# First batch of a graph attention kernel: another order of k, q, v and scores, the norm on ScalarE, the first packs over DRAM

## The edit

x1 of the first element is normalised on ScalarE as `z * rstd + shift`, with `shift = -mean * rstd` from GpSimd. The last tile of layer 0 has its statistics taken from PSUM, and its scale, bias and relu are done on VectorE in two operations, while ScalarE does the other three. The order is k0 q0 v0 v1 v2, the four scores of step 0, v3 k1 q1. The packs of k0 and q0 go over DRAM: each half is written once and read twice, k0 on the SyncE queue and q0 on the GpSimd queue.

```diff
-FIRST = (("v", 0), ("v", 1), ("k", 0), ("q", 0), ("v", 2), ("v", 3), ("k", 1), ("q", 1))
+FIRST = (("k", 0), ("q", 0), ("v", 0), ("v", 1), ("v", 2), ("v", 3), ("k", 1), ("q", 1))
+FIRST_SCORES = 5
...
+    first_dram = {m: nc.dram_tensor(f"first_{m}", [2, P, N], F32).ap() for m in "kq"}
...
-            pack("k", 0, 0)
+            for half, split in ((0, stage_hi["k"]), (1, stage_lo["k"])):
+                sp.wait_ge(split, 1)
+                sp.dma_start(first_dram["k"][half], f32(stage["k"][half][:, :])).then_inc(first_kept["k"][half], 16)
+            for half in range(2):
+                sp.wait_ge(first_kept["k"][half], 16)
+                for part in (half, half + 2):
+                    sp.dma_start(f32(kp[part * HD:(part + 1) * HD, 0, :, :]).rearrange("p j n -> p (j n)"),
+                                 first_dram["k"][half]).then_inc(packed["k"], 16)
...
             for t in range(NT):
-                layer_norm_rstd(0, 0, t, y_mv, y_eps, y_rstd)
-            for half, split, parts in ((0, stage_hi["q"], (1, 0)), (1, stage_lo["q"], (3, 2))):
+                need(pool, x1_done, t - 1)
+                layer_norm_rstd(0, 0, t, y_mv, y_eps, first_rstd)
+                pool.wait_ge(first_rstd, t + 1)
+                nc.gpsimd.tensor_scalar(shift[:, t:t + 1], mv_ln[:, 0, t % 2, 0:1], rstd[:, 0, t % 2, 0:1], -1.0,
+                                        ALU.mult, ALU.mult).then_inc(y_rstd, 1)
+            for half, split in ((0, stage_hi["q"]), (1, stage_lo["q"])):
                 pool.wait_ge(split, 1)
-                for part in parts:
+                pool.dma_start(first_dram["q"][half], f32(stage["q"][half][:, :])).then_inc(first_kept["q"][half], 16)
+            for half in range(2):
+                pool.wait_ge(first_kept["q"][half], 16)
+                for part in (2 * half, 2 * half + 1):
                     pool.dma_start(f32(qp[part * HD:(part + 1) * HD, 0, :, :]).rearrange("p j n -> p (j n)"),
-                                   f32(stage["q"][half][:, :])).then_inc(packed_q0, 16)
+                                   first_dram["q"][half]).then_inc(packed_q0, 16)
...
-                pe.wait_ge(yT_relu, NT * b + NT)
+                pe.wait_ge(yT_relu, NT * b + NT - 1)
+                pe.wait_ge(last_relu, 1)
...
+            for t in range(NT):
+                x1_transpose(0, t, first_xT_bank[t])
             for n, (kind, i) in enumerate(FIRST):
-                if n < 2:
-                    for t in (2 * n, 2 * n + 1):
-                        x1_transpose(0, t, first_xT_bank[t])
...
                 dense(kind, 0, i, range(NT), dense_bank[n % 2])
-            scores(0, 0, (0, 1, 2))
-            scores(0, 0, (3,))
+                if n == FIRST_SCORES - 1:
+                    scores(0, 0, (0, 1, 2))
+                    scores(0, 0, (3,))
...
-            copy_outT(B - 1)
+            copy_outT(B - 1, range(NT - 1))
+            act.wait_ge(outT_st, NT * B)
+            copy_outT(B - 1, (NT - 1,))
...
+            def first_x1_norm(t):
+                act.wait_ge(y_rstd, t + 1)
+                tile = x1_tile(0, t)
+                nc.scalar.activation(z[:, tile, :], z[:, tile, :], ACT.Identity, bias=shift[:, t:t + 1],
+                                     scale=rstd[:, 0, t % 2, 0:1]).then_inc(x1_done, 1)
...
-            for t in range(NT):
-                xT_high(0, t, first_xT_bank[t])
-            for n, (kind, i) in enumerate(FIRST):
+            first_x1_norm(0)
+            for t in range(1, NT):
+                first_x1_norm(t)
+                xT_high(0, t - 1, first_xT_bank[t - 1])
+            xT_high(0, NT - 1, first_xT_bank[NT - 1])
+            for n, (kind, i) in enumerate(FIRST[:FIRST_SCORES]):
                 dense_out(kind, i, dense_bank[n % 2], 0, 0)
             for j in range(J):
                 exp(0, 0, j)
+            for n, (kind, i) in enumerate(FIRST[FIRST_SCORES:], FIRST_SCORES):
+                dense_out(kind, i, dense_bank[n % 2], 0, 0)
...
-                out_stats(B - 1, t)
+                out_stats(B - 1, t, out_bank[t % 2][:, :])
...
+            last_y = v[:, 0, NT - 1, :]
+            dve.wait_ge(yT_in, 16)
+            dve.wait_ge(bn_first, 2)
+            nc.vector.tensor_scalar(last_y, last_y, bn_scale[:, 0, NT - 1:NT], bn_bias[:, 0, NT - 1:NT],
+                                    ALU.mult, ALU.add).then_inc(last_scaled, 1)
+            dve.wait_ge(last_scaled, 1)
+            nc.vector.tensor_scalar(last_y, last_y, 0.0, None, ALU.max).then_inc(last_relu, 1)
...
             for t in range(NT):
+                need(dve, y_rstd, t - 1)
                 add_y(0, t, first_y_bank[t])
                 x1_stats(0, t)
-                if t > 0:
-                    x1_norm(0, t - 1)
-                if t > 1:
-                    xT_low(0, t - 2, first_xT_bank[t - 2])
-            x1_norm(0, NT - 1)
-            for t in (NT - 2, NT - 1):
+            for t in range(NT):
                 xT_low(0, t, first_xT_bank[t])
+            for n in (0, 1):
+                stage_low(*FIRST[n], dense_bank[n % 2], 0)
             fill_batches()
-            for n, (kind, i) in enumerate(FIRST):
-                if kind != "v":
-                    stage_low(kind, i, dense_bank[n % 2], 0)
             bias_and_max(0, 0, (0, 1, 2))
             bias_and_max(0, 0, (3,))
             negate_max(0, 0)
+            for n in (-2, -1):
+                stage_low(*FIRST[n], dense_bank[n % 2], 0)
```

More of the change, by code:

```diff
@@ L211, in gnn_program @@
             rstd = sb(l1, "rstd", [P, 2, 2, 1])
+            shift = sb(l1, "shift", [P, NT])
         consts_made = sem("consts_made")
@@ L270, in gnn_program @@
         packed_q0 = sem("packed_q0")
+        first_rstd = sem("first_rstd")
+        first_kept = {m: [sem(f"first_{m}{half}") for half in range(2)] for m in "kq"}
+        last_scaled = sem("last_scaled")
+        last_relu = sem("last_relu")
         v_done = sem("v_done")
@@ L937, in oT_high @@
                 copy(oT[0][:, g, :], recip[:, :]).then_inc(oT_hi, 1)
[L939 to L942, removed]
-            layer0_over(act)
-            for t in range(NT):
-                xT_high(0, t, first_xT_bank[t])
-            for n, (kind, i) in enumerate(FIRST):
+            def first_x1_norm(t):
[3 more added lines that the diff above has]
+                                     scale=rstd[:, 0, t % 2, 0:1]).then_inc(x1_done, 1)
+            act.wait_ge(bn_first, 1)
+            for t in range(NT - 1):
+                relu_yT(0, t, 0)
+            layer0_over(act)
+            first_x1_norm(0)
[4 more added lines that the diff above has]
+            for n, (kind, i) in enumerate(FIRST[:FIRST_SCORES]):
                 dense_out(kind, i, dense_bank[n % 2], 0, 0)
@@ L1057, in z_low, with out_stats @@
                     low(zT[1][:, t, :], z_bank[t][:, :], zT[0][:, t, :]).then_inc(z_lo, 1)
-            def out_stats(b, t):
-                dve.wait_ge(outT_sb, NT * b + t + 1)
-                nc.vector.bn_stats(st_bn[:, t, :], outT[:, t, :]).then_inc(outT_st, 1)
+            def out_stats(b, t, src=None):
+                if src is None:
+                    dve.wait_ge(outT_sb, NT * b + t + 1)
+                    src = outT[:, t, :]
+                else:
+                    dve.wait_ge(outT_ps, NT * b + t + 1)
+                nc.vector.bn_stats(st_bn[:, t, :], src).then_inc(outT_st, 1)
                 wait_apart(dve, outT_st, NT * b + t + 1)
```

## What the kernel has to compute

```python
W = expert_w[top1]                      # one of 4 experts for each b
out = adj @ (x @ W)                     # [16, 512, 512]
y = relu((out - mean[top1]) * rsqrt(var[top1] + eps) * gamma + beta)   # moments over all b of an expert
x = layernorm(x + y)                    # "x1" in the kernel
q, k, v = split_heads(x @ Wq.T), split_heads(x @ Wk.T), split_heads(x @ Wv.T)   # 16 heads of 32
a = q @ k.T * D ** -0.5 + 2 * adj
o = softmax(a) @ v                      # rows of a that are all zero give 0
x = layernorm(x + o @ Wo.T)
```

## Where the time went without the edit

| what | value |
|---|---|
| median of 3 runs | 2186.14 us |
| the profiled execution: its own time, its span | 2183.86 us, 2182.1 us |
| busy: TensorE, VectorE, ScalarE, GpSimd | 96%, 76%, 71%, 12% |
| mean granted TensorE clock | 0.992 |
| last product of layer 0 ends | 382.8 us |
| granted clock, 385 to 395, 395 to 405, 405 to 425 us | 0.65, 0.67, 1.00 |
| granted clock, 425 to 435, 435 to 445 us | 0.53, 0.96 |
| TensorE idle before the first scores (start 428.6 us) | 6.3 us |
| TensorE idle before the first y transpose (389.8 us) | 7.0 us |
| scores of step 1 start | 432.4 us |
| rate of all DMA while the packs run, about 412 to 444 us | 119 to 134 GB/s, mostly |
| rate of all DMA about 445 to 448 us | 408, 405 GB/s |

### One profiled run, no edit

How to read it: one execution, slowest core, us unless ns; L and a number is a source line. 1 busy time by engine, 2 the same in 40 slices (tenths; PEclk the granted TensorE clock), 3 DMA queues, 4 the chain that set the end, 5 groups by cost and what they waited for, 6 DMA issues and landing times.

```text
span 2182.1 us, 42732 instructions
## 1 busy us (share of the span) xinstructions
PE 2097.5 (96%) x14435; PEld 1667.3 (76%) x14435; DVE 1649.9 (76%) x4559; ACT 1546.9 (71%) x3501; POOL 262.4 (12%) x664
## 2 busy tenths in 40 slices
PE   6999999689999999999999999999999999999996
PEld 5778888567777777777777777777777777777774
DVE  5887888476868686868686868686868686868676
ACT  3544444287878787878787878787878787878774
POOL 0000000110202020202020202020202020202011
PEclk9999999799999999999999999999999999999999
DMA  6444354587777777777777777777877777777761
GB/s 242 155 157 159 115 173 135 81 144 135 132 140 131 140 132 140 131 140 133 140 132 139 133 141 130 142 132 138 136 139 132 139 133 138 137 146 124 139 97 45
DMA packets 148756, 297.21 MB, mean 136 GB/s; under 512 B 14514, under 2 KB 14546, under 8 KB 148434
## 3 DMA queue, kind: packets, MB, share of 16 engines
q1 hardware_dynamic: 136914, 255.92, 63.5%
q0 software_dynamic: 11648, 38.81, 6.2%
HBM read 110.12 MB, written 50.33 MB: 74 GB/s over the span
## 4 chain that ended last, share of the span: by engine, by line
PE 66%; DVE 10%; ACT 9%; DMA 3%; issue 3%; SPq 0%; POOL 0%; DVEq 0%; ACTq 0%; POOLq 0%
PE bank L647 23%; PE bank L691 13%; PE bank L678 10%; PE bank L663 8%; PE bank L584 5%; PE bank L567 5%; ACT prob L920 4%; DMA qp<-stage_q 3%; ACT probT L818 3%; DVE prob L1261 3%; DVE st_ln L1219 1%; DVE z L1234 1%; DVE probT L1275 1%; DVE z L1226 1%; DVE recip L1292 1%
## 5 line engine op out<-in xcount | busy, mean ns | idle before, releaser
L920 ACT ACTIVATE prob<-prob,neg_max 128x512 f32<-128x512 f32 x1024 | 731.4, 723 | 16.1 <-DVE neg_max L1270 14.0
L1261 DVE CUSTOM_DVE_ANT_0 prob<-bank,adj_sb 128x512 f32<-128x512 f32 x1024 | 657.9, 685 | 93.0 <-PE bank L663 90.9
L818 ACT ACTIVATE probT<-bank 128x512 f32<-128x512 f32 x824 | 457.1, 594 | 327.4 <-PE bank L691 325.8
L691 PE MATMUL bank<-ident,prob 128*128 128x128 f32 x4096 | 541.6, 274 | 3.3 <-ACT probT L818 3.1
L691 PEld LDWEIGHTS bank<-ident,prob 128*128 128x128 f32 x4096 | 466.3, 140 | 100.2 <-issue 44.9
L663 PE MATMUL bank<-kp,qp 128*128 128x512 f32 x1024 | 348.2, 421 | 19.3 <-DVE row_max L1261 9.4
L1275 DVE COPY probT<-bank 128x512 f32<-128x512 f32 x200 | 136.0, 683 | 160.1 <-PE bank L691 160.1
L678 PE MATMUL bank<-probT,v 128*32 128x256 f32 x4096 | 247.6, 382 | 4.1 <-DVE probT L1275 3.3
L663 PEld LDWEIGHTS bank<-kp,qp 128*128 128x128 f32 x1024 | 176.3, 190 | 58.7 <-DVE row_max L1261 21.8
L647 PE MATMUL bank<-wvT,xT 128*128 128x512 f32 x768 | 198.2, 401 | 6.5 <-DVE xT L999 6.5
L920 ACT ACTIVATION_READ_ACCUMULATOR prob<-prob,neg_max 128x1 f32 x1024 | 204.1, 199 | 0.0
(11 more groups left out here) (127 smaller groups left out, 2051.7 us busy)
## 6 DMA issues: line engine op xcount, KB each, us to landing
kp<-stage_k SPq DMA_DIRECT2D x256, 256.0 KB, 7.1
qp<-stage_q SPq DMA_DIRECT2D x252, 256.0 KB, 9.5
x_raw<-in_x_dram SPq DMA_DIRECT2D x16, 1024.0 KB, 7.6
adj_raw<-in_adj_t_dram SPq DMA_DIRECT2D x16, 1024.0 KB, 9.7
outT_spill<-outT SPq DMA_DIRECT2D x16, 1024.0 KB, 5.2
v<-outT_spill SPq DMA_DIRECT2D x16, 1024.0 KB, 15.6
adj_sb<-in_adj_dram SPq DMA_DIRECT2D x64, 256.0 KB, 9.8
z<-in_x_dram POOLq DMA_DIRECT2D x64, 256.0 KB, 4.6
```

What stands on the lines that cost most here:

```text
L691: ins = nc.tensor.transpose(t_bank[j % 2][:, mt * P:(mt + 1) * P], prob[:, s % 2, j, mt * P:(mt + 1) * P], ident[:, :])
L818: return nc.scalar.activation(dst, src, ACT.Copy, scale=scale)
L920: nc.scalar.activation(prob[:, s % 2, j, :], prob[:, s % 2, j, :], ACT.Exp, scale=2.0, bias=neg_max[:, s % 2, j:j + 1], accum_out=row_sum[ ...
L1261: nc.vector.tensor_tensor_reduce(prob[:, s % 2, j, :], s_bank[j][:, :], adj_sb[:, t, :], 1.0, LOWEST, ALU.add, ALU.max, row_max[:, g % 2, ...
```

## A guess before measuring

Two chains were taken to bound the start of layer 1: norm and transposes before the dense products, then packs before the scores (14.37 us). Earlier second scores, warmer clock and finished exponentials summed to about 3 us gained: 2183 us, range 2177.5 to 2189.

## Timing with the edit

About level: a run takes 0.49% more time than it did.

The changed kernel takes 2196.21 us, the median of 7 runs (2192.16 to 2201.17), beside 2186.0 us for the kernel before (2184.92 to 2187.47): the ratio is 1.0049, with a 95% interval of 1.0038 to 1.006. It is about 10 us slower.

A forecast was written before the change was run, and what follows sets the result against it.

The forecast's parts named there:

- The relu and the statistics from PSUM: Start of layer 1's first batch: split relu removes a 0.73 us activation; start at 388.8 us, transposes beginning at 389.79 before.
- The norm on ScalarE, k0 first: Ahead of the dense products: k0 starts near 401.3 us, q0 ends near 409.2, over 2 us sooner.
- The packs of k0 and q0: Before step 0's scores: two 5.1 us DRAM transfers in a row give scores near 420.5 us instead of 428.6.
- The strongest way named for a slower end: Packs: 32-partition destination limits them to about 125 GB/s; scores near 427 us, time 2191; slower by over 0.2%: chance 0.12.
- A lost clock: TensorE before step 0's scores: a clock lost in the 3 us gap would take about 2 us back.
- The second scores: Step 1's scores, behind v3, k1 and q1: near 430.5 us, against 432.4 before.
- The warmer clock and the finished exponentials: Around step 1's scores: a warmer clock and exponentials already done add 1 to 2 us of gain.
- The step that failed: Behind layer 1's first batch: fifteen batches, TensorE 96% busy, stay untouched, so only the first steps' shift counts.
- the products of k1 and q1 behind the scores: Between the scores of steps 0 and 1: v3, k1 and q1 together take 8.2 us.

## Review

### Why the prediction was wrong

**The main cause.** The change puts the scores of step 0 before the products v3, k1 and q1. k1 and q1 are therefore packed later (a pack is the DMA that lays a part of k or q out for the scores): their packs are issued at 433.8 and 436.6 us instead of 420.8 and 429.2, while the DMA engines stand idle from 425 to 435 us. These packs go from SBUF to SBUF at some 125 GB/s and fill the DMA engines; ScalarE waits 2.6 us for k1's before it can stage k2, and 2.4 us for the 1 MB load of the next element queued behind them, and holds up TensorE both times. That the new order costs the time is shown from both sides. Moving the scores alone, in the kernel before, makes it slower by 12 us (2199.57 beside 2187.39 us). Putting v3, k1 and q1 back before the scores, with all the rest of the change kept, makes it 2184.47 us, slightly faster than the kernel before (ratio 0.9989). That most of it goes through the DMA is shown by a third kernel: with the order kept but the load issued first and k1 and q1 packed over DRAM, 7 of the 10 us come back (ratio 1.0014 instead of 1.0049), and of the 9.7 us lost behind the first transposes of the exponentials 0.8 are left in its trace.

**The relu and the statistics from PSUM: right.** They were to start the transposes of y 1 us sooner. Measured from the end of layer 0 they start after 6.04 instead of 7.04 us.

**The norm on ScalarE, k0 first: right.** k0 was to start at 401.3 us, 18.5 us after the end of layer 0, and q0 to be over 2 us sooner. k0 starts 18.5 us after it, and q0 ends 2.0 us sooner.

**The packs of k0 and q0: right in kind, too small in size.** The scores were forecast for 420.5 us, 37.7 us after layer 0; they start after 41.1. Two transfers of 5.1 us were counted, read from loads of the same size in the kernel before. Measured are 6.0 us for the write and 5.5 for the last read, and 1.8 us between them in which GpSimd takes up the completion and issues the reads one after the other. 3.4 us of the gain were not there. The strongest way named for a slower end, that the 32 destination partitions hold the packs to 125 GB/s, did not happen: reads from DRAM into the same 32 partitions landed 4.6 us after issue, where a pack over SBUF took 9 to 12 us (medians), and the DMA engines moved up to 366 GB/s while writes and reads ran together. A lost clock was priced at 2 us for a gap of 3 us before the scores; the gap was 6.2 us, and v3 behind it took 3.42 us where the products behind it took 2.88.

**The second scores: the sum was mis-sized.** They were forecast 2 us sooner than before and come 2.4 us later; 3.4 of these 4.4 us are the late scores of step 0. The warmer clock and the finished exponentials, counted as a gain of 1 to 2 us, were real: at the first transposes of the exponentials only 1.0 us of the 2.4 is left.

**The step that failed.** The prediction said that the batches behind are untouched, "so only a shift of the first steps counts", and it ended its sum at the second scores. It counted the products of k1 and q1 behind the scores (8.2 us), but not that their packs, and all that is queued behind these, move with them: this term stood at nothing, and it measured 9.7 us. In the traces +1.0 us at the first transposes of the exponentials becomes +3.5 over the wait for k1's packs, +5.1 over the slow stretch behind it, +8.1 over the wait for the load and +10.7 over the slow stretch behind that. Just over half of the 9.7 us is idle time of TensorE (2.80 us instead of 0.25, and 3.56 instead of 1.06); the rest is matmuls at the lower clock: the window from 445 to 455 us has a granted clock of 0.68 where the kernel before has 1.00, and the same 32 matmuls take 3.64 instead of 1.93 us.

**Why the packs' wait was worth less than it looked.** The profile before shows TensorE idle for 6.3 us before the first scores. But the DMA engines were full in this gap, with packs that the next steps needed. With only the packs of k0 and q0 put over DRAM the kernel took 2186.6 us, ratio 1.0001: q0's last read, which shared the engines with k1's packs, then took 7.6 us.

The Trainium skill, SBUF — State Buffer, "Summary: rules for kernel authors", gives 436 GB/s for transfers within SBUF and about 358 GB/s for those with HBM. The traces differ for these packs: about 121 GB/s over SBUF (409 to 429 us of the kernel before, DMA engines full), 405 GB/s a little later (445 to 449 us), when what was left was the write of x1 to DRAM and the load from it. Each of these packs goes to 32 partitions. The measurement decides.

The load was not slow by itself: issued before the packs of k1 and q1, it landed in 9.8 us and cost ScalarE no wait. The Trainium skill, DMA: Bandwidth & Descriptors, "Queues, rings and completion order", says that on each DMA engine the descriptors of one issuing queue are consumed in the order of the ring. The trace agrees: the load, on the queue of the packs, behind 2 MB of them and 1 MB of x1, took 20.7 us to land.

**The price of the order itself.** It was hidden by what the rest of the change gained. With the order kept, the wait for the load gone and that for k1's packs down to 1.0 us, the ratio is 1.0014; with the old order and the rest of the change it is 0.9989, a difference of some 5 us. In the traces it stands ahead of the first transposes of the exponentials, which start 56.7 us after layer 0 in the one and 50.2 in the other. TensorE is idle for 7.4 us before the scores in the one, since the products that could fill this wait stand behind them, and v3 behind it runs at the lower clock; with the old order there was no such wait.

**What stays open.** How these 5 us divide between the idle time, the clock and the load, which also delays q0's packs by about 1 us, was not tested. The seven executions of the kernel after lie 9 us apart, the seven before beside them within 2.6. A part of this may be the clock behind the first scores: v3's product took 3.42 us in the traced execution and 4.15 to 4.76 in those of three variants with the same order, where the idle time before it was 6.6 to 7.6 us instead of 6.2; it was not traced from run to run. Why packs within SBUF move at a third of the rate that writes and reads over DRAM reached was not tried.

### What to carry to other kernels

When an operation is moved behind another, follow each thing that it feeds, its DMA above all: a transfer that starts later ends later, and everything in its queue with it, even if the engine that was moved looks better off. An idle stretch of the bottleneck engine is only free time if the DMA engines are free in it too; look at their share in the window before you shorten it. And count the clock behind each new wait of TensorE: here idle times of 2.8 and 3.6 us were followed by slow matmuls that cost 1.6 and 2.6 us more. Last, carry a forecast to a point where both kernels do the same work in step again; this one stopped some 30 us short of it.

### What the runs showed of the hardware

- The rate of full DMA engines depended on the way: about 121 GB/s for packs from SBUF to 32 partitions of SBUF, up to 366 GB/s when halves were written to DRAM and read back into the same partitions (writes and reads together).
- On the GpSimd queue a chain of write and read of 256 KB cost more than two landings: 6.0 and 5.5 us, and 1.8 us between for the completion and the issues.
- After TensorE had been idle for 2.80 us, at 444.3 us, with gaps of 0.24 and 0.33 us behind it, its clock was at the lower of its two levels (1.2 GHz) by 450.6 us: the product with v took 3.64 us there, 1.93 at 2.4 GHz. With an idle time of 1.20 us in the same place it stayed at 2.4 GHz.
- The normalisation of 128x512 values took 0.52 us on VectorE and 0.81 us on ScalarE. Still the last one ended 1.0 us sooner, counted from the first transpose of y (9.8 us behind it instead of 10.8), as VectorE had only the sums and statistics left.
